# Fewer pieces of expert work beside the first sequence's feed-forward and q/k/v, more beside its attention

## The chip, the cores and the metric

The kernel runs on all 8 cores of one Trainium2 chip. The batch has 16 sequences of 512 tokens and 256 features; every core computes two whole sequences with a copy of all weights, and no core talks to another. The metric is the device time of the slowest core, in microseconds (us). The profile shows the slowest core of one execution, here core 6.

## The reference, cut to what matters

Each sequence goes through a Mamba layer, a mixture of eight experts, a feed-forward network (FFN), an attention of 16 heads and the same FFN again:

```
x = x + L0_attn_a(layernorm(x))   # mamba, then mixture of experts, each with its residual
x = x + ffn(layernorm(x))         # h = silu(x wg) * (x wu); h wd
x = x + attention(layernorm(x))
x = x + ffn(layernorm(x))

# mixture of experts, on the layer-normed h
for e in range(8):
    h1 = silu(h_in @ w1[e].T + b1[e])
    out = out + w[..., e:e+1] * (h1 @ w2[e].T + b2[e])

# attention, per head (16 features each), q and k of length one
g_dist = arccos(clip(q k^T, -1 + 1e-7, 1 - 1e-7))
score = (1 + g_dist) ** -3.2
k_tilde = score / (row sums of score) / (column sums of score)
out = (k_tilde / row sums of k_tilde) v
```

## The kernel before, in words

A core runs three blocks, one after the other, with a barrier between them: Mamba of sequence 0; Mamba of sequence 1 beside the experts of sequence 0; and the third block, which the change touches. The third block holds, for sequence 0, the FFN, q/k/v, the attention and the last FFN; for sequence 1, the experts, the FFN, q/k/v, the attention and the last FFN.

The order of the third block is one list of steps, written by `attention_order`. Each engine (TensorE, VectorE, ScalarE, GpSimd, and SyncE, which issues the DMAs) walks the whole list in order and does its own part of each step, waiting on semaphores for what the others have to deliver. A step that stands earlier in the list is therefore ahead on every engine's queue, and an engine that waits in one step does nothing of the later ones.

`beside(a, b)` merges two lists: each step carries a weight, and the steps are placed at even shares of the two lists' total weights. `take(n)` cuts steps from the head of the list of expert steps until their weights reach n. The weight of one `up` or `down` step is 1.7, and loads, `mix` and `silu` weigh nothing.

The expert steps (`moe_steps`), for sequence 1:

- `h_stats`, `rstd`, `h_norm`, `logit_mm`, `logits`, `rank`, `route_turn`, `seed`: layer norm, router and ranking.
- `up e f`, f = 0 to 3: one quarter of expert e's first matrix product (four matmuls, line L1245), taken from PSUM by VectorE (L725). `silu e` is one ScalarE instruction over the four quarters (L1026).
- `down e j`, j = 0 to 3: the second product for 128 tokens (eight matmuls, L1257). `mix e` adds the result, weighted, to the residual on VectorE (L737).
- `w_1_load e`, `w_2_load e`: weights, two buffers each; the load of expert e waits on SyncE until expert e - 2 has been used (L502, L507).

I call an `up` or a `down` step a piece: 32 + 32 of them for the eight experts.

The steps of the FFN (`ffn_steps(n)`): `ffn_stats` (L104), `ffn_rstd`, `ffn_norm`, `ffn_take` (turn, L129), six `ffn_gate` (L1273, taken by L760), one `ffn_silu` (ScalarE, L1038), six `ffn_up` (L1283, multiplied in by L766), four `ffn_down` (L1290, added by L773). Those of q/k/v (`qkv_steps(q)`): `t_stats`, `t_ln`, four `t_qkv` (L1306, L1308, taken by L795 and L796), `t_squares` (L802), `t_norm` (two small ScalarE instructions, L1049 and L1050, around VectorE's L808 and L811), two `t_turn` (L1320, split into three bf16 parts by L822 to L826), and `spill`: the parts go to DRAM, and `stack i` reads them back as 16 DMAs (L523, L524) into the stacked operands of eight heads. Only then can the first scores of these heads be computed.

The attention goes by groups of four heads, g = 0 to 3 for sequence 0 and 4 to 7 for sequence 1. `t_make h t` is one matmul of scores (L1331), clipped and copied by VectorE (L837); `t_log h` is two ScalarE logarithms (L1060, L1062), `t_diff h` their difference on GpSimd for even heads (L1127) and on VectorE for odd ones (L844); then `t_tanh`, `t_atan`, `t_log1` and `t_weigh` (L1071, L1076, L1081, L1086) go over two heads at a time on ScalarE; `t_sum` and `t_keys` (L851 to L864) scale the values, and `t_values` (L1342), `t_o_turn` (L1350) and `t_o_norm` (L877 to L887) form the output of the group, one group later in the list. `t_log` of head h waits for the difference of head h - 2. ScalarE needs one of three function tables at a time; a change of table is an instruction of its own (L97).

The list of the third block before the change:

```
order += beside(ffn_steps(0) + qkv_steps(0), take(55))
order += [("stack", 0)] + [x for _, x in take(30)]
order += [x for _, x in heads(0)]
...
order += beside(s[:cut], take(1000) + ffn_steps(1) + qkv_steps(1))
```

`heads(0)` are the 16 `t_make` of group 0, and `s[:cut]` are groups 0 to 2 of the attention up to the first `t_weigh` of group 2. So 41 of the 64 pieces stand ahead of the first `t_make` and 23 behind it, beside the attention, followed there by the FFN and q/k/v of sequence 1. From `t_weigh` of group 2 on the list is the same before and after the change.

Of the kernel before, what the change touches and what calls it, by code (L numbers as in the profile page):

```python
# [139 lines left out]
def beside(a, b):  # L140

    def placed(x, which):
        whole, at, out = sum(n for n, _ in x), 0.0, []
        for n, s in x:
            out.append(((at + n / 2) / max(whole, 1e-9), which, s))
            at += n
        return out
    return [s for _, _, s in sorted(placed(a, 0) + placed(b, 1), key=lambda x: x[:2])]
# [67 lines left out]
def ffn_steps(n):  # L216
    s = [(2, ("ffn_stats", n)), (1, ("ffn_rstd", n)), (2, ("ffn_norm", n)), (1, ("ffn_take", n))]
    s += [(1.7, ("ffn_gate", n, m)) for m in range(FH)] + [(1, ("ffn_silu", n))]
    s += [(1.7, ("ffn_up", n, m)) for m in range(FH)] + [(2.6, ("ffn_down", n, j)) for j in range(J)]
    return s  # L220


def qkv_steps(q):
    s = [(2, ("t_stats", q)), (3, ("t_ln", q))] + [x for j in range(J + 1) for x in ([(2, ("t_qkv", q, j))] if j < J else []) + ([(1, ("t_squares", q, j - 1))] if j else [])]
    s += [(2, ("t_norm", q)), (3, ("t_turn", q, 0)), (3, ("t_turn", q, 1)), (0, ("spill", q))]
    return s


def attention_order():
# [7 lines left out]
    def take(n):  # L237

        out = []
        while experts and sum(x for x, _ in out) < n:  # L240
            out.append(experts.pop(0))
        return out
# [24 lines left out]

    order = [x for _, x in experts[:4]]
    del experts[:4]
    order += beside(ffn_steps(0) + qkv_steps(0), take(55))  # L270
    order += [("stack", 0)] + [x for _, x in take(30)]
    order += [x for _, x in heads(0)]
    s = []
    for g in range(NG):
# [18 lines left out]
def program(nc, io):  # L293
# [7 lines left out]
    with ExitStack() as whole:  # L301
# [171 lines left out]
        def block_of(order, mamba=None, moe=None, direct=False, ffn=(), qkv=(), att=None, starts=False):  # L473
# [3 lines left out]
            with nc.Block() as block:  # L477
# [655 lines left out]
                def _(pe):  # L1133
# [255 lines left out]
        early = FfnScratch(att["score"][:, 0].rearrange("p h j t -> p (h j t)"), pa[:], pa[:])  # L1389
        later = FfnScratch(h1_flat, pf, pd)  # L1390
        block_of(attention_order(), moe=1, ffn=((0, early), (1, later), (0, later), (1, later)),

                 qkv=(QkvScratch(room, room[:, 5 * J * D:6 * J * D].rearrange("p (k t) -> p k t", t=T), pa[:], pa[:]),
# [51 lines left out]
```

## Time and profile before

| what | us |
|---|---|
| median of 3 runs | 1120.27 |
| lowest and highest run | 1119.14, 1128.71 |
| span of the profiled execution, slowest core (6) | 1118.1 |
| spans of all cores | 1112.1 to 1118.1 |
| third block: its first VectorE instruction to the end of the span | 451.3 to 1118.1 |
| first scores (`t_make 0 0`) | 603.75 |

The profiled execution has no time of its own beside its span; 1118.1 is 2.2 us under the median, which is what lies around the span (launch and end) together with the scatter of the runs. Views of windows show busy time per engine; idle time of an engine counts only where the others wait for it.

### The profile page before, as it was taken

Reading aid. Unit: us, or ns where it says so; the run is one execution under the profiler, and the core shown is the slowest. Engines: PE = TensorE matmul, PEld = TensorE weight load, DVE = VectorE, ACT = ScalarE, POOL = GpSimd, SP = SyncE. Lnnn points to the kernel's source line nnn. Section 1 sums busy time; section 2 is a strip of 40 time slices with the busy share of each in tenths; the row PEclk is TensorE's granted clock in tenths of the full one; section 3 lists DMA queues with packets and bytes.
Section 4 is the critical chain, followed back from the end, with each engine's and each line's share of the span. In section 5 each row is a group of like instructions: output and inputs, shape, how many; then the busy total and the mean of one; then the engine's idle time right before and its main releaser. Section 6 shows DMA issues by size and latency. Waiting matters only on the chain.

```text
span 1118.1 us, 6195 instructions; the slowest of 8 cores (1112.1 to 1118.1 us)
## 1 busy us (share of the span) xinstructions
PE 651.1 (58%) x2072; PEld 352.2 (32%) x2072; DVE 786.2 (70%) x862; ACT 604.4 (54%) x450; POOL 236.4 (21%) x96
## 2 busy tenths in 40 slices
PE   4711111369988862699986777857152535455277
PEld 2200000234654442447652443433110212123044
DVE  4699999778999998443644467686975686583432
ACT  1752222037655530112112798894979999999400
POOL 0225555202255443000101103031112030311000
PEclk9755555678999986689997898978565668688579
DMA  8000000020212000201174061000350070000000
GB/s 250 1 0 0 0 0 0 1 76 19 64 50 76 19 1 0 76 2 55 38 121 105 19 76 19 0 1 0 83 50 0 8 68 0 0 1 19 0 1 19
DMA packets 18287, 36.76 MB, mean 33 GB/s; under 512 B 2104, under 2 KB 12864, under 8 KB 17872
## 3 DMA queue, kind: packets, MB, share of 16 engines
q1 hardware_dynamic: 18256, 36.38, 15.3%
q8 instruction: 16, 0.26, 0.1%
q14 instruction: 15, 0.12, 0.0%
HBM read 32.17 MB, written 4.19 MB: 33 GB/s over the span
## 4 chain that ended last, share of the span: by engine, by line
ACT 21%; PE 17%; DVE 12%; issue 6%; DMA 2%; POOL 1%; SPq 1%; DVEq 0%; ACTq 0%
ACT score L1081 4%; ACT score L1076 4%; PE pb L1245 3%; ACT score L1071 3%; ACT score L1086 3%; ACT log_m L1060 3%; DVE n_c L851 2%; ACT L97 2%; PE pb L1257 2%; PE pb L1273 2%; DVE score L837 2%; DMA w<-in_w 1%; POOL score L1127 1%; ACT score L1062 1%; PE pa L1283 1%
## 5 line engine op out<-in xcount | busy, mean ns | idle before, releaser
L1003 ACT ACTIVATE decay<-delta_dx,neg_a 128x511 f32<-128x511 f32 x128 | 81.8, 709 | 136.1 <-DVE state L647 133.6
L1127 POOL TENSOR_TENSOR score<-score,log_m 128x2048 f32<-128x2048 f32 x16 | 73.1, 4566 | 364.1 <-ACT score L1062 364.1
L647 DVE TENSOR_TENSOR_SCAN state<-decay,state 128x2048 f32<-128x2048 f32 x32 | 143.7, 4491 | 1.1
L1245 PE MATMUL pb<-mt,w 128*128 128x512 f32 x256 | 122.4, 614 | 9.9 <-DMA w<-in_w 9.9
L1257 PE MATMUL pb<-w,h 128*128 128x256 f32 x512 | 124.2, 401 | 5.7 <-issue 5.7
L1342 PE MATMUL pb<-score,v_n 128*32 128x512 f32 x256 | 46.2, 887 | 124.6 <-DVE v_n L864 124.6
L1257 PEld LDWEIGHTS pb<-w,h 128*128 128x128 f32 x512 | 103.9, 203 | 28.7 <-issue 14.1
L97 ACT ACT_TABLE_LOAD x58 | 74.4, 1283 | 67.8 <-PEq L441 66.2
L1114 POOL TENSOR_TENSOR y<-y,state 128x1024 f32<-128x1024 f32 x30 | 71.0, 2366 | 132.7 <-DVE state L647 132.7
L851 DVE TENSOR_REDUCE n_c<-score 128x4 f32<-128x2048 f32 x32 | 71.6, 2279 | 35.8 <-ACT score L1086 35.8
L837 DVE TENSOR_SCALAR score<-pa 128x512 f32<-128x512 f32 x128 | 81.0, 683 | 10.9 <-PE pa L1331 9.4
L1111 POOL TENSOR_TENSOR y<-y,state 128x1024 f32<-128x1024 f32 x30 | 70.8, 2359 | 70.5 <-DVE state L654 69.4
L1060 ACT ACTIVATE log_m<-score 128x2048 f32<-128x2048 f32 x32 | 60.8, 1900 | 45.4 <-DVE score L837 26.1
L1189 PE MATMUL pa<-bc,pick 96*128 96x512 bf16 x32 | 16.4, 513 | 117.3 <-DVE state L654 117.3
L1331 PE MATMUL pa<-q_stack,k_stack 128*128 128x512 bf16 x128 | 53.6, 456 | 47.1 <-DVE score L837 47.1
L641 DVE TENSOR_TENSOR state<-delta_dx,pa 128x2048 f32<-128x2048 f32 x32 | 73.0, 2282 | 3.2 <-POOL y L1114 3.2
L654 DVE TENSOR_TENSOR state<-state,pa 128x2048 f32<-128x2048 f32 x32 | 73.0, 2280 | 0.6
L1245 PEld LDWEIGHTS pb<-mt,w 128*128 128x128 f32 x256 | 50.1, 198 | 59.5 <-issue 47.5
L1062 ACT ACTIVATE score<-score 128x2048 f32<-128x2048 f32 x32 | 61.1, 1910 | 1.0
L1342 PEld LDWEIGHTS pb<-score,v_n 128*32 128x32 f32 x256 | 10.1, 155 | 156.7 <-DVE v_n L864 128.5
L1081 ACT ACTIVATE score<-score,acos_bias 128x4096 f32<-128x4096 f32 x16 | 58.5, 3700 | 0.1
L1071 ACT ACTIVATE score<-score 128x4096 f32<-128x4096 f32 x16 | 57.1, 3610 | 2.3 <-DVE score L844 2.2
(201 smaller groups left out, 1107.2 us busy)
## 6 DMA issues: line engine op xcount, KB each, us to landing
w<-in_w SPq DMA_DIRECT2D x32, 512.0 KB, 3.5
q_stack<-qk_parts SPq DMA_DIRECT2D x32, 128.0 KB, 8.3
k_stack<-qk_parts SPq DMA_DIRECT2D x32, 128.0 KB, 8.9
qk_parts<-qk_part SPq DMA_DIRECT2D x2, 1536.0 KB, 5.5
xa<-in_x SPq DMA_DIRECT2D x2, 512.0 KB, 3.4
w_in<-in_w_in SPq DMA_DIRECT2D x1, 1024.0 KB, 7.7
out<-x_res SPq DMA_DIRECT2D x2, 512.0 KB, 2.9
w_gate<-in_w_gate SPq DMA_DIRECT2D x1, 768.0 KB
```

The costliest lines, as they stand in the source:

```text
L97: self.act.preload_act_table_set(name)
L641: dve.tensor_tensor(state[:, n % 2], dx, pa[:, 0:1, :].to_broadcast([P, C, T]), ALU.mult).then_inc(u_done, 1)
L647: dve.tensor_tensor_scan(out=flat, data0=decay[:, n % 2].rearrange("p c t -> p (c t)"), data1=flat, initial=0.0, op0=ALU.mult, op1=ALU.add ...
L837: dve.tensor_scalar(att["score"][:, g % 2, h % HG, t], pa[:, i % 2], -1.0 + 1e-7, 1.0 - 1e-7, ALU.max, ALU.min).then_inc(cos_ready, 1)
L851: cht.inc(dve.tensor_reduce(att["n_c"][:, hh], att["score"][:, g % 2, hh], AX.X, ALU.add))
L1003: last = act.activation(decay[:, n % 2, c, 1:], delta[:, c, 1:], ACT.Exp, scale=neg_a[:, c, n:n + 1])
L1060: act.activation(att["log_m"][:, h % 2], s, ACT.Ln, scale=-1.0, bias=1.0).then_inc(logm_done, 1)
L1071: act.activation(pair(g, hf), pair(g, hf), ACT.Tanh, scale=0.25).then_inc(tanh_done, 1)
L1081: act.activation(pair(g, hf), pair(g, hf), ACT.Ln, scale=-2.0, bias=acos_bias[:, 0:1]).then_inc(log1_done, 1)
L1127: pool.tensor_tensor(s, s, att["log_m"][:, h % 2], ALU.subtract).then_inc(diff_pool, 1)
L1245: last = pe.matmul(bank, w_1[:, e % 2, k, f * P:(f + 1) * P], mt[:, k], start=k == 0, stop=k == KD - 1)
L1257: last = pe.matmul(pd[:, j // 2, (j % 2) * D:(j % 2 + 1) * D], h1[:, e % 2, f, j * P:(j + 1) * P], w_2[:, e % 2, f, :], start=f == 0, stop ...
```

## The change

It takes 26 instead of 55 weight units of expert steps beside the first FFN and q/k/v, and 0 instead of 30 behind `stack 0`. The steps that are no longer there stay at the head of the list from which `take(1000)` draws, so they come beside groups 0 to 2 of the attention, ahead of the FFN and q/k/v of sequence 1.

```
-    order += beside(ffn_steps(0) + qkv_steps(0), take(55))
-    order += [("stack", 0)] + [x for _, x in take(30)]
+    order += beside(ffn_steps(0) + qkv_steps(0), take(26))
+    order += [("stack", 0)] + [x for _, x in take(0)]
```

Counted from the two lists: ahead of the first `t_make` stand 24 `up`, 17 `down`, 5 `silu` and 8 `mix` steps before, and 6 `up`, no `down`, 1 `silu` and no `mix` after. From the first `t_make` to `ffn_stats 1` there are 23 pieces before and 58 after. ScalarE changes its table 15 times between the first `t_make` and `t_norm 1` before, and 23 times after. The expert steps ahead of the first `t_make` after the change are the router and its ranking, `up 0 0` to `up 1 1`, `silu 0` and the loads up to `w_1_load 2`.

## Rows read from the trace of the kernel before

**Rows 1.** The page: busy time, share of the span and instructions of each engine.
```profile
PE 651.1 (58%) x2072; PEld 352.2 (32%) x2072; DVE 786.2 (70%) x862; ACT 604.4 (54%) x450; POOL 236.4 (21%) x96
```

**Rows 2.** Busy time in four stretches of core 6, from the block's start.
```profile
core 6: us, PE busy (x) PEld busy (x) DVE busy (x) ACT busy (x) POOL busy (x), PEclk, DMA share, GB/s
451.20:603.75 152.55, 132.52 (x428) 82.61 (x429) 68.72 (x132) 25.16 (x24) 4.16 (x4) 0.89 0.32 70
603.75:683.90 80.15, 58.18 (x193) 36.01 (x195) 52.55 (x69) 67.27 (x31) 13.55 (x3) 0.88 0.31 45
683.90:783.00 99.10, 70.50 (x242) 34.42 (x234) 70.37 (x109) 76.78 (x36) 18.44 (x7) 0.84 0.00 0
783.00:1118.10 335.10, 159.65 (x554) 72.72 (x554) 197.48 (x249) 255.15 (x105) 45.21 (x10) 0.70 0.14 21
```

**Rows 3.** Chain of waits, 560 to 800 us: start, duration, what.
```profile
565.23 5.57 DMA qk_parts<-qk_part
...
578.30 14.95 DMA w<-in_w
593.29 8.90 PE pb L1245 x16
```

**Rows 4.** One tile, k_stack, 560 to 612 us: issue to landing.
```profile
DMA to landing us min/median/max: 4.1/9.2/14.0
```

**Rows 5.** Timeline of VectorE at the end: the last FFN alone.
```profile
1071.47 1.41 DVE L104 BATCH_NORM_STATS2 f_stats<-x_res 128x6 f32<-128x256 f32 x4
...
1083.80 0.69 DVE L760 COPY h<-pb 128x512 f32<-128x512 f32 x1 [1.02 <-PE pb L1273]
...
1113.58 0.69 DVE L773 TENSOR_TENSOR x_res<-x_res,pb 128x512 f32<-128x512 f32 x1 [4.49 <-PE pb L1290]
```

**Rows 6.** Timeline of the first FFN and q/k/v, all engines.
```profile
451.88 0.41 DVE L104 BATCH_NORM_STATS2 f_stats<-x_res 128x6 f32<-128x256 f32 x1
...
461.51 3.59 PE L1212 MATMUL pb<-w_rt,mt 128*128 128x8 f32 x16
...
481.00 3.78 PE L1226 MATMUL pb<-b,h 8*128 8x256 f32 x8 [1.18 <-DVE h L710]
...
523.30 1.41 DVE L104 BATCH_NORM_STATS2 t_stats<-x_res 128x6 f32<-128x256 f32 x4
...
550.37 0.31 ACT L1049 ACTIVATE ss<-ss 128x128 f32<-128x128 f32 x1 [20.16 <-DVE ss L808]
```

**Rows 7.** Groups by line and shape over the whole span: busy, mean ns.
```profile
L1245 PE MATMUL pb<-mt,w 128*128 128x512 f32 x256 | 122.4, 614 | 9.9 <-DMA w<-in_w 9.9
L1342 PE MATMUL pb<-score,v_n 128*32 128x512 f32 x256 | 46.2, 887 | 124.6 <-DVE v_n L864 124.6
L1331 PE MATMUL pa<-q_stack,k_stack 128*128 128x512 bf16 x128 | 53.6, 456 | 47.1 <-DVE score L837 47.1
L1026 ACT ACTIVATE h<-h 128x2048 f32<-128x2048 f32 x8 | 15.3, 1910 | 40.8 <-DVE h L725 40.7
```

**Rows 8.** Timeline of TensorE, groups 0 and 1: pieces at full clock, and values.
```profile
613.30 7.35 PE L1257 MATMUL pb<-w,h 128*128 128x256 f32 x24
620.49 7.03 PE L1245 MATMUL pb<-mt,w 128*128 128x512 f32 x16
...
682.35 5.24 PE L1342 MATMUL pb<-score,v_n 128*32 128x512 f32 x32 [4.79 <-DVE v_n L864]
```

**Rows 9.** Timeline of ScalarE: a table change, and the waits of groups 0 and 2.
```profile
614.30 1.28 ACT L97 ACT_TABLE_LOAD   x1
615.59 1.91 ACT L1026 ACTIVATE h<-h 128x2048 f32<-128x2048 f32 x1
...
629.50 1.91 ACT L1060 ACTIVATE log_m<-score 128x2048 f32<-128x2048 f32 x1 [6.83 <-DVE score L844]
...
782.96 0.31 ACT L1049 ACTIVATE ss<-ss 128x128 f32<-128x128 f32 x1 [13.21 <-DVE ss L808]
783.30 0.40 ACT L1050 ACTIVATE ss<-ss,norm_bias 128x128 f32<-128x128 f32 x1
783.61 7.29 ACT L1081 ACTIVATE score<-score,acos_bias 128x4096 f32<-128x4096 f32 x2
```

## The prediction

> **What bounds the kernel now.** I read the page's busy shares first: no engine is near full over the span [rows 1], so what matters is which queue holds the others up, stage by stage. The diff leaves the first two blocks alone, so I cut the third block at three events that can be found in both kernels: the first score matmul, `ffn_stats 1` (the experts of sequence 1 are done) and the ScalarE half of `t_norm 1` [rows 2]. In the first stretch TensorE is busy 132.5 of 152.6 us; it is the bound, and 9.9 of its 20 idle us are one wait for weights [rows 7]. In the second and third ScalarE is busy 67 of 80 and 77 of 99 us, TensorE 58 and 70: neither is full, they wait for each other through the common order. In the fourth ScalarE is busy 255 of 335 us and sets the pace of the second sequence's attention.
>
> The event that joins the third stretch to the fourth is `t_norm 1`: ScalarE stands idle 13.2 us for it at 783 and then runs on with `t_log1` of group 2 [rows 9]. Everything behind it on ScalarE is in the same order after the change, and nothing in it depends on earlier work that would come later than this. So the question is one time: when does `t_norm 1` start? What it moves, the end moves, one for one.
>
> **The change, stretch by stretch.** What is moved: 35 pieces (18 `up`, 17 `down`), four `silu`, eight `mix` steps (experts 0 to 3) and the loads of weights that go with them, from ahead of the first scores to behind them. Removed and added: nothing but ScalarE's table loads. A piece costs TensorE 1.72 us at full clock (four `up` pieces in a row took 7.03, three `down` pieces 7.35 with a slow start [rows 8], and the last FFN's gates, of the same shape, came every 1.72 [rows 5]); over the whole span an `up` matmul averages 0.614 us, since it takes twice as long at the half clock [rows 7]. So 35 pieces are 60.2 us of TensorE.
>
> *First stretch, block start to first score.* Before, TensorE's sum sets it, so the naive gain is 60 us. It isn't to be had: with the pieces gone the dependent chain FFN, then q/k/v, then spill and stack is the bound.
> - The FFN alone, from statistics to the last addition, took 42.8 us at the end of the kernel (1071.47 to 1114.27) [rows 5]. From 451.9 [rows 6] that gives 494.7.
> - The router still stands between its steps and is passed in order: `h_stats` ahead of `ffn_norm` about 1 us, `h_norm` with its turn 3.4, `logit_mm` 3.6 and `seed` 3.8 at half clock (half of it at full) [rows 6], `rank` 3.7 and `route_turn` 0.6 ahead of the last FFN products: 12.4 to 16, I take 15. `t_stats` then starts at 509.7, against 523.3: 13.6 gained.
> - `t_stats` to the spill's issue took 41.9 us (523.30 to 565.23) [rows 3, 6] with TensorE full. Now: about 2 us less in the four `t_qkv` (fewer pieces between them), 1.7 less for a `mix` on VectorE, but `silu 0` and its table back (1.91 + 1.28 [rows 9]) are ahead of `t_norm 0` on ScalarE, 3.2 more, and the first products run at half clock, 2.6 more: 44. The spill goes at 553.7, 11.5 us earlier.
> - Spill to first score took 38.5 us. The stacks were issued by 577.8, the slowest landed after 14.0, the median after 9.2 [rows 4], so by 587 to 592; TensorE came to the scores only at 603.75, as it first waited for weights queued behind the stacks until 593.29 and then did five pieces [rows 3]. After the change nothing stands between: 22 to 26.6 us, I take 25, a gain of 13.5.
>
> Together 25 us (18 to 32): first score at 579. SyncE's loads of experts 2 and later leave the queue behind `stack 0`, and come to stand beside `stack 1`: `w_1_load 7` and two `w_2_load` are behind its 16 DMAs. I cost that at nothing: `up 7` comes 13 pieces and one `t_values` later, some 28 us, against 22.5 for the stack; without that cover it is the 9.9 us that the same queue cost before [rows 7].
>
> *Second stretch, first score to `ffn_stats 1`.* Before 80.15 us with 58.2 of TensorE [rows 2]. After it also holds 35 more pieces (60.2), `t_values 0` (5.2 [rows 8]), 16 more `t_make` (0.42 each, 6.7 [rows 7]) and a turn (0.7): 131 of TensorE. The floor is that sum with 4 us idle for the first scores: 135. The ceiling is the idle share of before (22 of 80): 180. Between them I walked the new order by hand with the durations of rows, each engine strictly in order. The waits that I found, from the first score as zero:
> - ScalarE: `silu 1` stands ahead of `t_log 2` and waits for `up 1 2` and `up 1 3`, which TensorE reaches only after the 16 scores (9.8): 4.5 us idle. `t_log 3` then starts at 27 to 29, against 25.8 before [rows 9].
> - TensorE: group 0 runs from piece to piece until 86; then `t_values 0` waits for the scaled values until 91, as `t_sum` and `t_keys` stand behind three evacuations on VectorE.
> - VectorE: `t_diff 5` is behind the evacuations of `up 6 0` to `up 6 2`, and these behind `t_values 0` on TensorE: `t_log 7` waits for it from 93 to 105, 12 us of ScalarE, with nothing else to do.
> - Then the turn of group 0 and score evacuations cost TensorE some 8 us in small waits.
>
> The last `mix` ends at 148. That is 68 more than before (55 to 100).
>
> *Third stretch, `ffn_stats 1` to `t_norm 1`.* Before 99.1 us. It loses `t_values 0` and 12 `t_make`, and keeps the chain: the FFN alone 42.8 [rows 5], statistics to `t_norm` 27.1 (523.30 to 550.37) [rows 6], and `t_values 1` in between 5.4: floor 75. Ceiling: the 99 of before. The new order has `ffn_rstd 1` between the two `t_log1` of group 1, which ScalarE reaches about 10 us early and waits; `ffn_silu 1` behind `t_log 8`; `t_values 1` between two `ffn_up`; so it is coupled much as before. By the walk 90: 9 less (24 to 0).
>
> *The sum*: -25 + 68 - 9 = +34 us. First score 579, `ffn_stats 1` 727, `t_norm 1` 817, plus the unchanged 335 gives a span of 1152; with the 2.2 us by which the median exceeds the span, 1154. The bounds: -32 + 55 - 24 = -1 and -18 + 100 - 0 = +82.
>
> In one sentence: before, TensorE's 35 pieces fill waits of the first FFN and q/k/v at almost no cost; after, that prologue has some 40 us of idle TensorE, and behind it the pieces come into an order in which TensorE already has to do everything that `t_norm 1` waits for.
>
> **The rivals.**
> *ScalarE paces the attention, and the pieces hide in TensorE's idle time.* From first score to `t_norm 1` TensorE is idle 50 us (179.3 less 58.2 and 70.5) [rows 2], nearly the 60 that come. ScalarE's own work grows by four `silu` (7.6) and eight table loads (10.2 at 1.28 [rows 9]): 144 to 162. With the 35 idle us that it has now, that is 197, 18 more; less 25, the sum is -7: 1113, and 1103 if its idle time falls by ten too. It decides if ScalarE's work, not TensorE's, ends last ahead of `t_norm 1`. Against it: 28.6 of the 50 idle us lie after `ffn_stats 1`, where no pieces are left to fill them.
>
> The rows show a table load of 1.28 us with the next instruction 0.01 us behind its end [rows 9]. The Trainium skill, ScalarE: Activation LUTs, section "What ACT_TABLE_LOAD costs", puts a whole switch at about 2.66 us with a drain; by that the eight loads would be 21 us instead of 10 and this rival 1124, an estimate from that page. The trace doesn't show the drain here, so I stay with 1.28.
>
> *Nothing is filled.* The second stretch keeps its idle share: 180, so -25 + 100 - 9 = +66, 1186. For it: the waits that couple the engines grow with the number of steps between two uses of a queue. Against it: 22 idle us of before are partly waits at fixed places (first scores, values), which don't grow.
>
> *The idle prologue runs at half clock.* If the first stretch, with TensorE waiting every few us, stays at 1.2 GHz, the FFN's and q/k/v's 40 us of products double at most; hidden waits apart, the gain of 25 is gone and the sum is some +59: 1179. The last FFN, with nothing beside it, says no: by 1083.80 its gates come every 1.72 us and keep that through waits of 1 us [rows 5]. After the 9.9 us wait the first pieces ran at half clock for some 4 us, 2 us lost (8.90 against 7.03 for 16 matmuls) [rows 3, 8]; after the stack's wait I expect the same once more. The Trainium skill, TensorE: Matmul & The Clock Gate, section "HAM oscillation", holds that idle gaps of TensorE throttle it again and every burst pays anew; it speaks against this change, and its price is the one in this paragraph.
>
> **How the numbers follow.** My forecast, 1132 to 1172 around 1154, 0.68. The hidden case, 1103 to 1124, 0.15, half of it under 1109. Between the two, up to 1131, 0.07. Nothing filled 0.06, half clock 0.04. About 1%, 11 us, is what a measurement of this kernel can tell from no change. Faster by over 1%: 0.08; within 1%: 0.14; slower: 0.78. The range leaves out the faster half of the hidden case and most of the two slow ones: 1112 to 1176, its ends within the bounds above.
>
> **What the profile of the changed kernel would show.** Right: the first L1331 near 579, with TensorE idle over 20 us ahead of it and TensorE's busy time in the first stretch down from 132 to 70 to 80; the first `f_stats` behind the experts near 727; ScalarE's L1049 near 817 with an idle time before it of over 10 us, released by VectorE; from there to the end 335 us. The wait of L1060 on L844 in group 1 would be some 12 us. Wrong: a second stretch under 125 us, in which L837 and L725 run without long waits and ScalarE is the busy one; or no idle time ahead of L1049; or a first score earlier than 570, which would say that the chain FFN to stack is shorter than the sum of its parts above.

## The result and the profile after

The changed kernel takes 1158.32 us (median of 3 runs, 1152.13 to 1162.94) against 1120.27: a ratio of 1.0323 with a 95% interval of [1.0233, 1.0413], slower by 38 us at the medians. The profiled execution spans 1156.5 us on its slowest core, again core 6, and 1144.3 us on its fastest, core 0. In some executions pairs of cores run at a lower granted clock and end later; below, a core whose record doesn't show that is called undisturbed, and where no ratio is given it is such cores that are compared.

The page's busy line and two of its groups:

```profile
PE 660.0 (57%) x2061; PEld 354.3 (31%) x2072; DVE 781.2 (68%) x862; ACT 613.6 (53%) x457; POOL 235.9 (20%) x96
...
L1245 PE MATMUL pb<-mt,w 128*128 128x512 f32 x256 | 122.6, 616 | 0.0
...
L97 ACT ACT_TABLE_LOAD x65 | 83.4, 1283 | 69.3 <-PEq L441 67.5
```

Over the span the instructions are those of [rows 1] and seven table loads more (65 against 58; 11 of TensorE's 2072 records are missing from this trace). TensorE is busy 9 us longer for the same matmuls: core 6 had a mean granted clock of 0.754, against 0.768 before. One wait is gone: the 9.9 us in which the pieces stood for weights [rows 7] are 0.0 now, because no piece stands between `stack 0` and the first scores any more. Nor do the last `up` pieces wait for the weights that are now behind `stack 1`, as the prediction had it.

The four stretches answer to [rows 2], whose columns they have. First core 6 after the change, the core of [rows 2]:

```profile
451.40:579.80 128.40, 73.07 (x220) 42.00 (x222) 48.79 (x98) 14.98 (x18) 4.16 (x4) 0.77 0.25 49
579.80:723.40 143.60, 127.55 (x439) 76.50 (x442) 87.84 (x128) 112.18 (x53) 18.12 (x4) 0.92 0.27 55
723.40:820.70 97.30, 71.31 (x194) 35.50 (x196) 50.57 (x88) 51.39 (x26) 13.22 (x6) 0.73 0.00 0
820.70:1156.50 335.80, 158.14 (x548) 73.02 (x552) 197.09 (x245) 255.19 (x105) 45.28 (x10) 0.70 0.14 21
```

Then core 0, before and after. It is the fairer pair, because its third stretch has nearly the same granted clock in both kernels (0.88 and 0.87), where core 6 has 0.84 [rows 2] and 0.73. Before:

```profile
451.20:597.50 146.30, 127.33 (x428) 78.91 (x429) 68.70 (x132) 25.19 (x24) 4.16 (x4) 0.92 0.31 73
597.50:677.70 80.20, 59.94 (x197) 36.50 (x199) 52.12 (x69) 67.27 (x31) 13.55 (x3) 0.87 0.30 45
677.70:777.00 99.30, 68.53 (x238) 33.64 (x230) 70.63 (x109) 76.76 (x36) 18.43 (x7) 0.88 0.00 0
777.00:1112.60 335.60, 158.11 (x554) 73.39 (x554) 198.09 (x249) 255.16 (x105) 45.27 (x10) 0.70 0.14 21
```

And after:

```profile
451.20:577.80 126.60, 73.26 (x220) 41.94 (x222) 46.56 (x89) 13.70 (x17) 4.16 (x4) 0.77 0.24 47
577.80:719.60 141.80, 127.38 (x439) 75.95 (x442) 86.10 (x128) 112.18 (x53) 18.13 (x4) 0.92 0.29 56
719.60:810.10 90.50, 61.85 (x194) 31.58 (x196) 50.46 (x88) 51.39 (x26) 13.22 (x6) 0.87 0.00 0
810.10:1144.30 334.20, 159.44 (x548) 72.16 (x552) 196.86 (x245) 255.19 (x105) 45.31 (x10) 0.70 0.14 21
```

Read them by TensorE: a stretch is its busy time plus its idle time. The first stretch lost 54.1 us of TensorE's work and only 19.7 us of length, so its idle time rose from 19.0 to 53.3. The second took in 67.4 us of work and grew by 61.6; its idle time fell from 20.3 to 14.4. The third lost 6.7 us of work and 8.8 of length, with 30.8 and 28.7 idle. Up to `t_norm 1` the loss is 33.1 us on core 0: 26.4 more idle and 6.7 more busy. So 34 us of TensorE were laid idle ahead of the first scores, and 8 of them came back behind.

The idle time can be seen in TensorE's timeline of core 6 (start, duration, instruction; in brackets the idle time before it and its releaser):

```profile
579.85 0.63 PE L1331 MATMUL pa<-q_stack,k_stack 128*128 128x512 bf16 x1 [31.41 <-DMA k_stack<-qk_parts]
...
644.99 7.07 PE L1257 MATMUL pb<-w,h 128*128 128x256 f32 x32
651.90 7.03 PE L1245 MATMUL pb<-mt,w 128*128 128x512 f32 x16
...
670.40 5.11 PE L1342 MATMUL pb<-score,v_n 128*32 128x512 f32 x32 [4.57 <-DVE v_n L864]
```

The wait of 31.4 us for the stacks is one block in which nothing else stands on the list; behind it the pieces run back to back, with `t_values 0` the longest wait. ScalarE, same core, has the waits that the prediction named:

```profile
595.35 1.91 ACT L1026 ACTIVATE h<-h 128x2048 f32<-128x2048 f32 x1 [3.65 <-DVE h L725]
...
683.93 1.91 ACT L1060 ACTIVATE log_m<-score 128x2048 f32<-128x2048 f32 x1 [11.34 <-DVE score L844]
...
820.72 0.31 ACT L1049 ACTIVATE ss<-ss 128x128 f32<-128x128 f32 x1 [21.44 <-DVE ss L808]
```

They are `silu 1` (predicted 4.5), `t_log 7` (predicted 12) and `t_norm 1` (13.21 before, [rows 9]).

### The profile page after: what moved, and what is told of

It reads as the page before. It is cut to its first block, busy times and chain, and to the rows that moved or that the text cites. A ratio compares the mean times of both kernels' runs of the same rounds, so it can differ in the third digit from the quotient of the medians.

```text
span 1156.5 us, 6192 instructions; the slowest of 8 cores (1144.3 to 1156.5 us)
## 1 busy us (share of the span) xinstructions
PE 660.0 (57%) x2061; PEld 354.3 (31%) x2072; DVE 781.2 (68%) x862; ACT 613.6 (53%) x457; POOL 235.9 (20%) x96
## 3 DMA queue, kind: packets, MB, share of 16 engines
q1 hardware_dynamic: 18256, 36.38, 14.4%
## 4 chain that ended last, share of the span: by engine, by line
PE 21%; ACT 17%; DVE 14%; issue 5%; another core or an unknown queue 3%; POOL 1%; DVEq 0%; ACTq 0%
PE pb L1245 4%; ACT score L1081 3%; ACT score L1076 3%; DVE n_c L851 3%; ACT log_m L1060 3%; PE pb L1257 3%; ACT score L1071 2%; PE pb L1273 2%; ACT score L1086 2%; DVE score L844 2%; DVE score L837 2%; ACT L97 1%; ACT score L1062 1%; PE pb L1342 1%
## 5 line engine op out<-in xcount | busy, mean ns | idle before, releaser
L1257 PE MATMUL pb<-w,h 128*128 128x256 f32 x512 | 121.4, 394 | 0.4 <-issue 0.4
L837 DVE TENSOR_SCALAR score<-pa 128x512 f32<-128x512 f32 x128 | 81.9, 683 | 45.3 <-remote 33.6
L1257 PEld LDWEIGHTS pb<-w,h 128*128 128x128 f32 x512 | 101.5, 198 | 23.8 <-issue 9.9
L1060 ACT ACTIVATE log_m<-score 128x2048 f32<-128x2048 f32 x32 | 60.8, 1901 | 84.6 <-DVE score L837 42.7
L851 DVE TENSOR_REDUCE n_c<-score 128x4 f32<-128x2048 f32 x32 | 71.6, 2277 | 31.4 <-ACT score L1086 31.4
L844 DVE TENSOR_TENSOR score<-score,log_m 128x2048 f32<-128x2048 f32 x16 | 42.2, 2641 | 27.3 <-ACT score L1062 27.3
```

Of the source, the lines that this page charges most:

```text
L837: dve.tensor_scalar(att["score"][:, g % 2, h % HG, t], pa[:, i % 2], -1.0 + 1e-7, 1.0 - 1e-7, ALU.max, ALU.min).then_inc(cos_ready, 1)
L851: cht.inc(dve.tensor_reduce(att["n_c"][:, hh], att["score"][:, g % 2, hh], AX.X, ALU.add))
L1060: act.activation(att["log_m"][:, h % 2], s, ACT.Ln, scale=-1.0, bias=1.0).then_inc(logm_done, 1)
L1257: last = pe.matmul(pd[:, j // 2, (j % 2) * D:(j % 2 + 1) * D], h1[:, e % 2, f, j * P:(j + 1) * P], w_2[:, e % 2, f, :], start=f == 0, stop ...
```

## The experiments

**Which amount of moved work costs what.** Three kernels take other numbers of pieces. The first takes none at all, not even the router, and is the sharpest test of the first stretch's sum.

```
-    order += beside(ffn_steps(0) + qkv_steps(0), take(26))
+    order += beside(ffn_steps(0) + qkv_steps(0), take(0))
```

> The change carried to its end: no expert step at all ahead of the first scores, the router too is beside the attention. Theory for the prologue as a sum of parts (router 15 us in the FFN's chain, silu 0 and its table 3 us): t_stats near 496, spill near 535, first score near 561, 18 us earlier than in the changed kernel; 6 pieces and the router come behind it, about 143.6 + 10 + 10 to 16, so ffn_stats 1 at 725 to 731: 0 to +8 us on the changed kernel, 1158 to 1166. Rival (the prologue is slow because an idle TensorE runs at half clock): spill after 545, the time 1168 or more.

1171.55 us, ratio 1.0424 [1.0355, 1.0494]. Its stretches on core 6:

```profile
451.20:559.80 108.60, 54.57 (x160) 31.50 (x160) 35.51 (x61) 7.04 (x9) 4.16 (x4) 0.74 0.27 53
559.80:727.80 168.00, 146.50 (x504) 87.70 (x504) 98.79 (x161) 127.43 (x64) 18.09 (x4) 0.88 0.25 51
```

On this core `t_stats` came at 493.3, the spill's issue at 534.6, the first score at 559.8 and `ffn_stats 1` at 727.8, all near the expected times: the chain FFN, q/k/v, spill, stack sets the first stretch, and behind it TensorE's work (146.5) plus 21.5 idle sets the second. The time of the whole missed: 1171.55 us lies above the expected 1158 to 1166 and on the rival's side. In the profiled execution four cores had their first scores at 559 to 560 us and ended at 1151.8 to 1154.5; the other four had them at 563 to 570, with TensorE busy 2 to 6 us longer in the first stretch (granted clock 0.71 to 0.73, against 0.74), and ended at 1162.1 to 1170.2. The cores of the kernel before (596 to 604) and of the change (577 to 586) lie apart there too; what makes some of them late is open.

The next two are the two halves of the change, each alone: only the 29 weight units beside the FFN removed, and only the 30 behind the stack.

```
-    order += beside(ffn_steps(0) + qkv_steps(0), take(55))
+    order += beside(ffn_steps(0) + qkv_steps(0), take(26))
     order += [("stack", 0)] + [x for _, x in take(30)]
```

> Only the first half of the change: 26 weight units beside the first FFN and q/k/v, and still 30 behind the stack. Theory (a piece that leaves idle TensorE time ahead of the first scores costs its full 1.7 to 1.8 us behind them, and the chain FFN, q/k/v, spill, stack can't be shortened further): the spill goes at 554 as in the changed kernel, 18 pieces fill the wait for the stack, first score near 588, 40 pieces behind it, ffn_stats 1 near 699, t_norm 1 near 797: +14 us on the kernel before, some 1134. Rival (the cost is ScalarE's: the order of silu steps, table loads and its waits for differences): two of the four moved silus stay ahead of the scores, so half of the +38, 1139, with ScalarE idle ahead of L1060 as long as in the changed kernel.

```
     order += beside(ffn_steps(0) + qkv_steps(0), take(55))
-    order += [("stack", 0)] + [x for _, x in take(30)]
+    order += [("stack", 0)] + [x for _, x in take(0)]
```

> Only the second half of the change: 55 units beside the first FFN and q/k/v, none behind the stack. Theory: the spill goes at 565 as before, TensorE idles through the stack's landing, first score near 591, 41 pieces behind it, ffn_stats 1 near 703, t_norm 1 near 801: +19 us on the kernel before, some 1139; with the first half's +14 the two make 33 of the 38. Rival (the cost is in the thinned prologue, its half clock and its dependent chain, not in the wait for the stack): under +6.

The first took 1156.62 us, ratio 1.0284 [1.0246, 1.0322]; the second took 1160.69 and 1160.94 us in its two undisturbed executions, with no ratio. Both were expected at a half of the change's cost and cost nearly all of it. Three stretches of the first (core 6), then of the second (core 1):

```profile
451.20:590.70 139.50, 105.72 (x325) 61.61 (x326) 58.86 (x115) 21.36 (x22) 4.16 (x4) 0.85 0.28 61
590.70:714.70 124.00, 95.76 (x335) 57.80 (x333) 70.20 (x103) 90.88 (x43) 18.09 (x4) 0.90 0.27 47
714.70:812.20 97.50, 65.47 (x202) 34.06 (x202) 56.49 (x96) 64.91 (x32) 13.21 (x6) 0.82 0.00 0
```

```profile
451.20:593.70 142.50, 100.73 (x324) 61.68 (x323) 60.03 (x117) 21.40 (x22) 4.16 (x4) 0.83 0.27 59
593.70:724.70 131.00, 101.99 (x338) 58.87 (x338) 74.77 (x103) 97.22 (x46) 18.07 (x4) 0.85 0.25 45
724.70:824.30 99.60, 67.51 (x202) 34.46 (x202) 55.37 (x96) 61.42 (x30) 13.23 (x6) 0.82 0.00 0
```

The first scores came at 590.7 and 593.7, near the expected 588 and 591, but the second stretches are 124 and 131 us where 111 and 112 were expected: I had taken the first 17 pieces to fill idle time of TensorE that is there, and they filled none. It rose from 20.3 to 28.2 and 29.0. The waits of TensorE in that stretch (total, times, longest) say by what; the kernel before, core 0, then the first half, core 6, then the second half, core 1:

```profile
PE pa L1331 <- DVE score L837: 10.8, 14, 6.6
PE pb L1257 <- issue: 4.9, 1, 4.9
```

```profile
PE pa L1331 <- DVE score L837: 13.9, 23, 4.4
PE pb L1257 <- ACT h L1026: 8.3, 1, 8.3
```

```profile
PE pb L1257 <- ACT h L1026: 8.1, 1, 8.1
PE pb L1342 <- DVE v_n L864: 6.8, 1, 6.8
```

The scores cost 3.1 us more than before in the first half and no more in the second. In both a `down` waits 8 us for a `silu` that stands behind ScalarE's attention steps. The kernel before has this wait too, of 4.9 us: the profile names no releaser ("issue"), but it ends at 662.67 us on core 0, 0.1 us behind the end of a `silu`. The change doesn't have it. The first half also keeps the wait for weights behind the stacks, 9.3 us ahead of its first scores. So the halves are not additive: each keeps waits, one of them longer than before, that the whole avoids.

**Does TensorE's work set the second stretch, or the place of the steps?** The steps of the change, merged with other weights, so that `ffn_stats 1` has 17 of ScalarE's group steps ahead of it and not 21:

```
-    order += beside(s[:cut], take(1000) + ffn_steps(1) + qkv_steps(1))
+    order += beside(s[:cut], [(0.6 * x, y) for x, y in take(1000)] + ffn_steps(1) + qkv_steps(1))
```

> The kernel after the change with the weights of the remaining expert steps times 0.6 when they are merged with groups 0 to 2: the same steps, no step added or removed, but the pieces stand closer together and ffn_stats 1 stands on the list behind t_tanh of group 1 (17 of ScalarE's group steps ahead of it) instead of behind the first t_log1 of group 1 (21); before the change it was 14. Theory (the place of ffn_stats 1 among group 1's steps sets the second stretch, as the engines pass the list together; TensorE has 16 us of idle time there): the second stretch falls from 142 to some 130, and the third, in which ScalarE has over 30 us to spare, stays at 90 to 93 on cores at the full granted clock: 8 to 12 us less, undisturbed cores 1131 to 1136 against 1142.4 to 1145. Rival (TensorE's work with small waits for VectorE at every piece sets the second stretch, wherever the group steps stand): under 4 us, 1139 to 1145.

1165.17 us, ratio 1.0348 [1.0315, 1.0382], no faster than the change, so on the rival's side (its cores, 1149 us at the least, were longer than it said, on a chip whose cores ran the kernel before in 1114 to 1130). Core 2:

```profile
579.90:720.20 140.30, 129.87 (x428) 77.62 (x428) 74.54 (x110) 95.98 (x46) 18.10 (x4) 0.87 0.29 57
720.20:817.40 97.20, 69.03 (x211) 35.83 (x211) 58.65 (x104) 64.91 (x32) 13.30 (x6) 0.82 0.00 0
```

ScalarE has 16 us less to do in the second stretch and it stays at 140: TensorE is busy for 130 of them. The steps that went behind `ffn_stats 1` made the third stretch 97, where core 0 of the change has 90.5; a part of that is the lower granted clock (0.82 against 0.87). The place of the steps took 4 us from TensorE's idle time in the second stretch (14.4 to 10.4), and its longer busy time, 129.9 against 127.4 at 0.87 and 0.92, gave most of it back: there is little to be had once TensorE is nearly full.

Taking work from TensorE is the direct test. This kernel leaves out half of the contraction in 32 of the moved pieces:

```
+                        ks = 1 if not direct and 2 <= e <= 5 else KD
-                        for k in range(KD):
+                        for k in range(ks):
...
+                        fs = FE // 2 if not direct and e <= 3 else FE
-                        for f in range(FE):
+                        for f in range(fs):
```

> The changed kernel with half of the contraction left out of 32 of the moved pieces (up of experts 2 to 5, down of experts 0 to 3; one of two, and two of four, steps over the contraction), every wait and every other instruction kept; its outputs differ by that. TensorE loses 32 x 0.86 = 27.5 us behind the first scores. Theory (TensorE's work paces the stretch from the first score to t_norm 1): the second stretch shrinks by 20 to 27 us, the end comes 20 to 27 us earlier than in the changed kernel, 1131 to 1138. Rival (the engines' waits at fixed places of the list pace it, ScalarE's for L844 and for the FFN's statistics): those waits stay, under 8 us.

The best undisturbed core took 1130.3 us against 1142.4: 12 us, between the two theories. No core of the profiled execution is undisturbed. Its core 0, which ended at 1145.1, shows what came between:

```profile
577.00:712.70 135.70, 115.06 (x346) 66.00 (x346) 88.16 (x131) 112.06 (x53) 18.10 (x4) 0.77 0.29 59
```

The stretch is only 6.1 us shorter than the change's 141.8, on the rival's side of the expectation. But the granted clock was 0.77 here, against 0.92 with the whole work, TensorE's busy time fell by 12.3 us and not by 27.5, and its idle time rose from 14.4 to 20.6. So on this core more than half of the missing work was paid back in clock; what a kernel with 27.5 us less at an equal clock would do stays open.

The clock makes the same test the other way round, in traces that are already there: two cores of one execution run the same instructions, and where only the granted clock differs, only TensorE is slower. In the third stretch of the change, cores 6 and 0 have VectorE and ScalarE busy for the same time (50.6 and 50.5, 51.4 and 51.4 us), but TensorE for 71.3 and 61.9: 9.5 us more of TensorE make the stretch 6.8 us longer. In the second stretch of the next run below, cores 4 and 0 have TensorE busy for 140.1 and 124.5 us at 0.83 and 0.95: 15.5 us more, and 150.2 against 140.2 us, 10.0 longer. So about two thirds of what TensorE takes longer come out behind it, and the rest is taken from its idle time. TensorE sets most of the pace there, not all of it.

The other side of the same question, ScalarE's waits. Two differences moved ahead in the change's list, so that `t_log 7` and `t_log 11` don't stand for them:

```
+    for x, ahead_of in ((("t_diff", 5), ("up", 6, 0)), (("t_diff", 9), ("ffn_up", 1, 3))):
+        order.remove(x)
+        order.insert(order.index(ahead_of), x)
```

> The changed kernel with two steps of VectorE moved ahead in the list: t_diff 5 ahead of up 6 0, t_diff 9 ahead of ffn_up 1 3. ScalarE's waits of 11.3 and 12.8 us for L844 in groups 1 and 2 go, TensorE's work is the same. Theory (TensorE paces): ScalarE arrives earlier and waits longer at ffn_rstd 1 and t_norm 1, the end moves by 0 to -4 us. Rival (ScalarE's waits are on the path): -11 to -24 us.

Undisturbed cores 1140.3 to 1143.3 against 1142.4 to 1145: 2 us. This is what the theory said. The waits of ScalarE from the first scores to behind `t_norm 1` on core 0 (total, times, longest), with the change and with this edit (whose added lines raise the line numbers by three: its L1063, L847 and L1052 are L1060, L844 and L1049 above):

```profile
ACT log_m L1060 <- DVE score L844: 29.4, 3, 11.6
ACT ss L1049 <- DVE ss L808: 19.0, 1, 19.0
ACT h L1026 <- DVE h L725: 5.1, 1, 5.1
ACT t_rstd L113 <- DVE t_mv L107: 0.5, 1, 0.5
```

```profile
ACT ss L1052 <- DVE ss L811: 17.2, 1, 17.2
ACT h L1029 <- DVE h L728: 9.9, 2, 6.3
ACT log_m L1063 <- DVE score L847: 9.3, 3, 6.8
ACT t_rstd L113 <- DVE t_mv L107: 8.6, 1, 8.6
```

20 us of waits for differences went, and most came back as waits for steps that TensorE feeds (`silu`, `t_stats`). ScalarE's waits in group 1 are a consequence, not the bound.

Last, ScalarE's extra work: the `silu` of sequence 1 as plain copies in the change, with no tables to change (it leaves out the function; the copies stay).

```
-                        tables.use(SILU)
+                        if direct:
+                            tables.use(SILU)
...
-                            act.activation(rows, rows, ACT.Silu).then_inc(h1_ready, FE)
+                            act.activation(rows, rows, ACT.Copy).then_inc(h1_ready, FE)
```

> The changed kernel with the eight silu steps of sequence 1 as plain copies on ScalarE, of the same size and at the same places, so that they need no table; the experts' activation is left out by that. 15 or so table loads of 1.28 us go from ScalarE, nothing from TensorE. Theory (TensorE paces): 3 us in the prologue (the table change ahead of t_norm 0) and 2 behind it, so 0 to -5 us on the changed kernel. Rival (ScalarE's work and table loads pace the attention): -12 to -20 us.

Ratio to the kernel before 1.0266 [1.0167, 1.0364], an interval too wide to tell it from the change; the best undisturbed core at 1138.1 against 1142.4: 4 us, as the theory said. Fifteen table loads are gone (65 to 50). The eight more that the change has in the critical stretches are not what it costs.

**The wait for weights behind the stacks.** The kernel before has a stall of 9.9 us that the change removes; is it tied to the pieces? In the kernel before, with one load issued earlier:

```
+    order.remove(("w_1_load", 5))
+    order.insert(order.index(("spill", 0)), ("w_1_load", 5))
```

> The kernel before, with one step moved: the load of w_1 for expert 5 ahead of the spill on SyncE's queue, where it was behind the 16 stack DMAs. Theory (TensorE's idle time ahead of the scores is lost for good): the wait of 9.9 us of TensorE for these weights goes, first score near 594, and every later event with it: -9 us, some 1111. Rival (the stack's landing at 588 to 592 or ScalarE's pace behind the first scores takes it back): 0 to -3.

Ratio 0.9927 [0.9887, 0.9967]. Three stretches on core 0:

```profile
451.20:588.20 137.00, 126.24 (x429) 78.97 (x430) 66.44 (x122) 23.91 (x23) 4.16 (x4) 0.95 0.32 78
588.20:668.50 80.30, 60.15 (x197) 36.43 (x199) 52.13 (x68) 67.26 (x31) 13.56 (x3) 0.86 0.29 40
668.50:767.80 99.30, 68.55 (x238) 33.60 (x230) 70.67 (x109) 76.76 (x36) 18.43 (x7) 0.88 0.00 0
```

The first stretch fell by 9.3 and the others not at all. Of the 19.7 us that the change gains there on core 0, one moved load gets 9.3 without moving a piece. The rest, 137.0 less 126.6, is what 35 pieces cost ahead of the scores: 10.4 us, against 52.8 behind them (61.6 more in the second stretch, 8.8 less in the third).

**Does the end follow `t_norm 1`?** ScalarE stands 11 to 13 us for it before the change and 19 to 21 after. If only ScalarE's order made that cost, two `t_log1` and two `t_weigh` of group 2 (16 us with their table) could go into the wait. In the kernel with the earlier load:

```
+    order.insert(order.index(("t_weigh", NG - 2, 1)) + 1, ("t_norm_late", 1))
...
-                    def t_norm(q):
+                    def t_norm(q, late=False):
+                        if q and not late:
+                            return
```

> The kernel before with the load of w_1 for expert 5 ahead of the spill, and with ScalarE's part of t_norm 1 behind t_weigh of group 2 instead of ahead of t_log1. Claim under test: before, ScalarE stands idle 13.2 us at t_norm 1 and everything behind it is moved one for one. Then 14.4 us of t_log1 and t_weigh fill that wait, t_norm itself comes some 2 us later, the stack for sequence 1 has 14 us of slack before t_log 16: -9 for the load and -10 to -13 for the wait, 1098 to 1103. Rival (the spill and the stack of sequence 1 are what ends last there): only the -9, and a new wait of ScalarE ahead of t_log 16.

Undisturbed cores 1103.5 to 1106, with the earlier load alone 1100 to 1106: no gain, the rival's side. ScalarE's wait moved 30 us down its queue (core 0; L1054, L1065 and L847 are L1049, L1060 and L844 before the edit):

```profile
778.27 0.29 ACT L1054 ACTIVATE ss<-ss 128x128 f32<-128x128 f32 x1
...
810.09 1.91 ACT L1065 ACTIVATE log_m<-score 128x2048 f32<-128x2048 f32 x1 [18.78 <-DVE score L847]
```

`t_norm 1` now passes with no wait, and `t_log 15` stands for `t_diff 13`, which VectorE reaches only behind the turns, `t_sum` and `t_keys` of group 2. So the differences were moved too, in that kernel and, with the same late half of `t_norm 1`, in the kernel after the change:

```
+    for x, ahead_of in ((("t_diff", 13), ("t_turn", 1, 1)), (("t_diff", 15), ("t_sum", 2, 0))):
+        order.remove(x)
+        order.insert(order.index(ahead_of), x)
```

> The kernel before the change with the weights of expert 5 issued ahead of the spill, ScalarE's half of t_norm 1 behind the two t_weigh of group 2, and VectorE's t_diff 13 and t_diff 15 moved ahead of t_turn 1 1 and of t_sum 2 0. With the first two edits alone the undisturbed cores ran 1103.5 to 1106 us, and ScalarE stood 18.8 us for t_diff 13 (L847), which VectorE reached only behind the split of the turns, t_sum and t_keys. Theory (behind t_norm 1 it is VectorE's queue that ends last, not ScalarE's): with the two differences ahead, t_log 15 starts some 18 us earlier and t_tanh's second half some 16 earlier; nothing in group 3 needs the group's scaled values. Undisturbed cores 1085 to 1091, -13 to -18. Rival (the chain behind t_norm 1, that is turn, spill, stack and the first scores of group 4, ends last anyway): the wait moves to t_log 16 and the cores stay at 1098 to 1106.

> The kernel after the change with ScalarE's half of t_norm 1 behind the two t_weigh of group 2 and t_diff 13 and t_diff 15 ahead of t_turn 1 1 and of t_sum 2 0. In the kernel after the change ScalarE stands 17 to 21 us ahead of t_norm 1, and the two t_log1 and two t_weigh behind it take 15.9 us with their table. Theory (ScalarE's queue and VectorE's queue behind t_norm 1 set the end, not the time of t_norm 1 as such): these 15.9 us go into the wait, t_norm 1 itself stays at 805 to 821, and the end comes 14 to 18 us earlier: undisturbed cores 1125 to 1130. Rival (the step of the prediction taken literally: what t_norm 1 moves, the end moves one for one, so where t_norm 1 stays the end stays): 1139 to 1145.

1116.07 us, ratio 0.9906 [0.9877, 0.9935], and 1153.69 us, ratio 1.025 [1.0209, 1.0291]. The fourth stretch on core 2, from ScalarE's `t_norm 1`, of the one and of the other:

```profile
779.90:1108.60 328.70, 162.39 (x554) 72.96 (x554) 194.65 (x249) 241.16 (x102) 45.49 (x10) 0.71 0.14 21
```

```profile
814.90:1143.50 328.60, 160.79 (x552) 72.51 (x552) 193.45 (x245) 241.19 (x101) 45.25 (x10) 0.71 0.15 21
```

Both theories missed, and the best cores ended near where the rivals put them, at 1100.6 and 1138.7: 14 of the 16 us that `t_log1` and `t_weigh` take left the stretch (255 busy to 241), but it fell only from 334 or 335 us to 329, and `t_norm 1` itself came 1 to 3 us later (third stretches of 101.9 and 91.8 us, against 99.3 and 90.5 on core 0 of the kernels without these edits). In the first of the two ScalarE then stands 12.1 us for `t_diff 17`, a group later, so the last run moves that one as well:

```
+    for x, ahead_of in ((("t_diff", 17), ("t_sum", 3, 0)), (("t_diff", 19), ("t_sum", 3, 2))):
+        order.remove(x)
+        order.insert(order.index(ahead_of), x)
```

> The kernel before the change with the edits of the run on the queue behind t_norm 1 and one more of the same kind: t_diff 17 and t_diff 19 ahead of t_sum 3 0 and t_sum 3 2. In that run ScalarE stood 12.1 us at 855 for t_diff 17 (L850), which VectorE reached only behind 14 us of t_sum and t_keys of group 3. Theory (the waits left behind t_norm 1 are places in VectorE's queue, one per group, and each can be lifted on its own): that wait goes, t_norm 1 to the end falls from 328.7 to 316 to 320, and the ratio to the kernel before is 0.978 to 0.985. Rival (the first scores of group 4, which came 46 us after t_norm 1, or the output step of the attention with its statistics end last): t_norm 1 to the end stays above 325, ratio 0.987 to 0.993.

Its median is 1142.47 us against 1151.54 for the kernel before on the same chip, with no ratio; the undisturbed cores ran 1100.0 to 1111, before 1104 to 1122. Core 0:

```profile
777.30:1108.10 330.80, 154.77 (x554) 70.97 (x554) 197.35 (x249) 241.30 (x102) 45.47 (x10) 0.71 0.14 21
```

The wait at `t_log 19` is gone and two others stand behind it, 7.1 us for the statistics of the FFN (`f_rstd`, at 882) and 8.4 us for a difference on VectorE (at 903); the stretch is 331, the rival's side. Behind `t_norm 1` another chain ends some 8 us later than ScalarE's order alone would (335 less 14 is 321, and 329 was found): which step of it (the first scores of group 4, the output of the attention, the statistics of the last FFN) was not isolated.

## Why the prediction was right, step by step

**First stretch.** `t_stats` was predicted at 509.7 and came at 510.27, the spill's issue at 553.7 and 554.2, the first score at 579 and 579.85, TensorE's busy time at 70 to 80 and 73.07. The kernel with nothing beside it bore the same sum out a second time. The point was to see that TensorE's sum, which set this stretch before, is replaced by a dependent chain that is only 25 us shorter; on core 0, whose first scores came 6 us earlier before the change than core 6's, 20. Two parts of the prediction's one sentence were off: the prologue has 55 us of idle TensorE on core 6 (53 on core 0), not "some 40", as its own busy time of 70 to 80 already said; and the pieces ahead of the scores came not "at almost no cost" but for 10.4 us, once the wait for weights is taken off.

**Second stretch.** 143.6 us against 148, `ffn_stats 1` at 723.4 against 727. The term was right for the reason given: 131 us of TensorE were counted and 127.5 found, and the idle time, which the walk through the list put at 17, was 14 to 16. The waits named were there, `t_log 7` with 11.34 and `silu 1` with 3.65. What the runs add is that this idle time stays between 10 and 29 us with 23 to 64 pieces beside it: it doesn't grow with them as a share would, and it isn't a store that pieces draw on. Up to `t_norm 1`, by TensorE's busy and idle time, differences to core 0 of before:

| kernel (core) | pieces behind | second stretch | TensorE idle in it | to `t_norm 1` | of it idle | of it busy |
|---|---|---|---|---|---|---|
| before (0) | 23 | 80.2 | 20.3 | 0 | 0 | 0 |
| first half (6) | 40 | 124.0 | 28.2 | +35.2 | +24.0 | +11.2 |
| second half (1) | 41 | 131.0 | 29.0 | +47.3 | +32.9 | +14.4 |
| the change (0) | 58 | 141.8 | 14.4 | +33.1 | +26.4 | +6.7 |
| none ahead (6) | 64 and the router | 168.0 | 21.5 | +45.3 | +33.9 | +11.4 |
| the change, denser (2) | 58 | 140.3 | 10.4 | +40.4 | +24.8 | +15.6 |
| earlier load (0) | 23 | 80.3 | 20.2 | -9.2 | -8.3 | -0.9 |

In each kernel that moves pieces most of the loss is idle TensorE, and most of that idle time is in the first stretch (14.8 and 22.8 for the halves, 34.4 for the change). The busy part has the granted clock beside it: in the first stretch 0.92 before, 0.85 and 0.83 for the halves, 0.77 for the change. A part of the rival on the half clock is in that, but the two halves bear 11 to 14 us of it and the change 7.

**Third stretch.** Predicted 90; 90.5 on core 0 and 97.3 on core 6. That is the term whose size was off on the profiled core: its fall of 9 is 1.8 there. On core 6 TensorE was busy 71.3 us in it at a granted clock of 0.73, on core 0 61.9 at 0.87: the walk had no term for a clock that falls in this stretch. On core 6 this miss of 7.3 us and the second stretch's 4.4 us the other way partly cancel; that the sum came so near is in part luck.

**Fourth stretch.** Predicted 335 unchanged; 335.8 and 334.2. The step "what `t_norm 1` moves, the end moves, one for one" held: on the cores of the table above, `t_norm 1` came at 767.8 to 824.3 us and the stretch behind it took 334.2 to 336.4 (330.1 with none ahead, where the list has one `t_log1` more in front of `t_norm 1`). But its reason, ScalarE's idle time at that place, was only a part of it: with that wait filled, 14 us of work left the stretch and it became 6 us shorter, of which some 4 reach the end, since `t_norm 1` comes later. The rest went to other waits, on VectorE's queue among them.

**The sum** on core 6: 24.2 us less in the first stretch (which starts 0.2 later), 63.5 more in the second, 1.8 less in the third and 0.7 more in the fourth: +38.4, the difference of the spans, where +34 was predicted.

**The rivals.** *ScalarE paces and the pieces hide*: no. TensorE is busy 127.4 of 141.8 us, the table loads of all eight `silu` are worth 4 us, and with a lighter list for ScalarE the stretch stays. Nor does a run show a table change that costs more than the load's 1.28 us. *Nothing is filled*: as a share, no (180 predicted, 142 to 144 found). Yet it holds in this form: beside the first attention there was no room for the pieces, since six of the 20 idle us were filled by 35 pieces. *The prologue at half clock*: in part. The granted clock of the first stretch fell to 0.77, and in the kernel with none ahead to 0.71 to 0.74, but the chain was in time all the same on core 6 of both.

The core claim, that TensorE already has to do everything that `t_norm 1` waits for, is borne out by the windows, by the waits that came back elsewhere, and by the cores on which a slower TensorE alone lengthened the second and third stretches, by two thirds of what it lost. The one run that took work from TensorE gave 12 of 27.5 us, at a lower clock. So TensorE sets most of the pace; how much of it the waits at fixed places of the list set is not settled.

## What to carry to other kernels

When filler work is moved out of a stretch, ask first what the stretch does without it: if a dependent chain takes over, only the difference between the filler's sum and that chain is gained, while the filler is paid nearly in full where the same engine is already the one that others wait for (here 35 pieces, 60 us of TensorE, cost 10.4 us ahead of the scores and 52.8 behind them). Idle time of an engine in a coupled stretch can be waits at fixed places, not room: count what stands in the list at each wait before calling it free, and don't expect half a move to cost half, since it can keep waits that the whole move avoids. The best use of this change's gain needs no piece moved: one weight load issued ahead of the 16 transfers that blocked it gave 9 of its 20 us, and with it a kernel 0.7% [0.3%, 1.1%] faster than the one before.

## What the runs showed of the hardware that was not expected

On some cores, in the midst of dense work, pieces took a time that fits neither the full level of 2.4 GHz nor the half of 1.2. TensorE's piece of eight matmuls took 1.89 us on core 0 of the changed kernel and 2.27 on core 6, from 700 us on, with the same instructions; both cores had run their pieces at a granted clock of 0.95 to 0.98 for the 109 us ahead. Core 6, its window (granted clock in the third column from the end) and one piece of its timeline, then the same of core 0:

```profile
699.70:722.00 22.30, 21.52 (x78) 15.89 (x78) 12.42 (x26) 17.75 (x8) 0.00 (x0) 0.81 0.00 1
```

```profile
717.52 2.27 PE L1257 MATMUL pb<-w,h 128*128 128x256 f32 x8
```

```profile
697.70:719.60 21.90, 20.05 (x83) 14.33 (x82) 14.10 (x30) 19.41 (x9) 0.00 (x0) 1.00 0.00 1
```

```profile
716.70 1.89 PE L1257 MATMUL pb<-w,h 128*128 128x256 f32 x8
```

From 700 to 719 us the record shows 0.81 to 0.82 on cores 6 and 7 and 1.00 on the other six, cores 4 and 5 of the same die among them. With half of the contraction left out whole pieces took 2.27 us as well, and all eight cores of that profile had 0.77 to 0.79 over the second stretch, so less work on TensorE did not keep a core from it. What starts it on one pair of cores and not on another, and whether the clock stands at such a value or changes between levels within a piece, stays open.
